# GroupNorm averages over channel groups: 32x32 transposes and row sums on VectorE in place of matmuls with an averaging matrix

**Profile.** How to read it: one execution, slowest core, us unless ns; L and a number is a source line. 1 busy time by engine, 2 the same in 40 slices (tenths; PEclk the granted TensorE clock), 3 DMA queues, 4 the chain that set the end, 5 groups by cost and what they waited for, 6 DMA issues and landing times.

```text
span 1966.6 us, 58923 instructions
## 1 busy us (share of the span) xinstructions
PE 1906.7 (97%) x21198; PEld 1704.2 (87%) x21198; DVE 1549.0 (79%) x2425; ACT 1262.0 (64%) x2179; POOL 1067.2 (54%) x1261
## 2 busy tenths in 40 slices
PE   1999999999999999999999999999999999999997
PEld 1888888888888888888888888988888988888986
DVE  6878778877788878887878878888788887888754
ACT  1666666666666666666666666666666666666663
POOL 4555555555555455555555555555555555555551
PEclk9999999999999999999999999999999999999999
DMA  7366666666666666666666666666666666666633
GB/s 247 109 212 212 220 219 209 221 210 223 219 209 211 220 224 216 212 209 222 224 214 212 211 222 224 211 213 211 224 213 218 215 213 224 211 212 219 216 113 132
DMA packets 237424, 411.68 MB, mean 209 GB/s; under 512 B 7648, under 2 KB 237280, under 8 KB 237408
## 3 DMA queue, kind: packets, MB, share of 16 engines
q1 hardware_dynamic: 237408, 411.47, 62.0%
HBM read 205.92 MB, written 205.52 MB: 209 GB/s over the span
## 4 chain that ended last, share of the span: by engine, by line
PE 96%; DVE 2%; issue 1%; ACT 1%; ACTq 0%; SPq 0%; POOL 0%; DMA 0%; DVEq 0%; POOLq 0%
PE f_bank L765 10%; PE y_banks L765 10%; PE y_banks L766 9%; PE ft_banks L814 9%; PE y_banks L767 9%; PE f_bank L766 9%; PE f_bank L767 9%; PE even_bank L829 6%; PE even_bank L830 6%; PE even_bank L831 6%; PE odd_bank L831 3%; PE odd_bank L829 3%; PE odd_bank L830 3%; DVE stats L571 1%; PE small_bank L783 1%
## 5 line engine op out<-in xcount | busy, mean ns | idle before, releaser
L347 POOL TENSOR_TENSOR x_lo<-x_ring,x_hi 128x448 fp32r<-128x448 f32 x896 | 936.3, 1065 | 764.2 <-ACT x_hi L467 759.8
L698 DVE SCALAR_TENSOR_TENSOR x_ring<-y_banks,bfuse,x_ring 128x896 f32 (+3 forms) x512 | 522.2, 1030 | 227.7 <-PE y_banks L767 227.7
L571 DVE BATCH_NORM_STATS2 stats<-x_ring 128x6 f32 (+1 forms) x896 | 512.8, 613 | 2.1 <-DMA x_ring<-in_x_dram 2.1
L467 ACT ACTIVATE x_hi<-x_ring 128x448 fp32r (+1 forms) x896 | 462.8, 566 | 0.0
L829 PE MATMUL even_bank<-band_hi,ft_hi 128*128 128x96 f16 (+3 forms) x3136 | 407.5, 203 | 0.0
L830 PE MATMUL even_bank<-band_lo,ft_hi 128*128 128x96 f16 (+3 forms) x3136 | 405.4, 202 | 0.0
L831 PE MATMUL even_bank<-band_hi_down,ft_lo 128*128 128x96 f16 (+3 forms) x3136 | 403.5, 201 | 0.0
L829 PEld LDWEIGHTS even_bank<-band_hi,ft_hi 128*128 128x128 f16 x3136 | 296.8, 98 | 91.3 <-issue 91.3
L689 DVE SCALAR_TENSOR_TENSOR ft_lo<-ft_hi,ft_banks 128x896 f16<-128x896 f16 x224 | 241.7, 1079 | 169.2 <-ACT ft_hi L484 169.2
L765 PE MATMUL f_bank<-x_hi,wn_hi 128*128 128x448 f32 (+1 forms) x896 | 351.4, 392 | 5.4 <-POOL wn_lo L382 5.4
L765 PE MATMUL y_banks<-o_hi,wfuse_hi 128*128 128x448 f32 x898 | 350.0, 390 | 5.8 <-DVE o_lo L682 2.9
(11 more groups left out here) (109 smaller groups left out, 2978.9 us busy)
## 6 DMA issues: line engine op xcount, KB each, us to landing
x_ring<-in_x_dram SPq DMA_DIRECT2D x224, 896.0 KB, 6.2
out_dram<-x_ring SPq DMA_DIRECT2D x224, 896.0 KB, 4.5
wconv_raw<-in_L_conv_W_conv_dram SPq DMA_DIRECT2D x1, 256.0 KB
wfuse_raw<-in_L_conv_W_fuse_dram SPq DMA_DIRECT2D x1, 128.0 KB
bfuse<-in_L_conv_b_fuse_dram SPq DMA_DIRECT2D x2, 0.5 KB
taps_row<-in_L_conv_wck_dram SPq DMA_DIRECT2D x2, 0.0 KB
taps_row<-in_L_conv_bck_dram SPq DMA_DIRECT2D x2, 0.0 KB
bconv<-in_L_conv_b_conv_dram SPq DMA_DIRECT2D x1, 0.5 KB
```

What stands on the lines that cost most here:

```text
L347: pool.tensor_tensor(x_lo[:, s, t, 0:CHUNK], x_ring[:, t, bass.ds(at, CHUNK)], x_hi[:, s, t, 0:CHUNK].bitcast(F32), ALU.subtract).then_inc ...
L467: nc.scalar.activation(x_hi[:, small_slot(j), t, 0:CHUNK], x_ring[:, t, bass.ds(at, CHUNK)], ACT.Copy).then_inc(xh_ready, 1)
L571: ins = nc.vector.bn_stats(stats[:, t, bass.ds(BN * k, BN)], x_ring[:, t, bass.ds(at, CHUNK)])
L698: ins = nc.vector.scalar_tensor_tensor(xs, y_pair[:, :, lo:hi], bfuse[:, h:h + 1], xs, ALU.add, ALU.add)
```

**Timings so far.**

- median of 3 runs: 1967.09 us (1966.94 to 1969.62)
- the profiled execution, its own time: 1968.43 us, span 1966.6 us
- busy share: TensorE matmul, VectorE, ScalarE, GpSimd: 97%, 79%, 64%, 54%
- share of the chain that ended last: TensorE, VectorE: 96%, 2%
- granted TensorE clock, mean: 0.998 of full speed
- one image (one pass of the seven steps): 59.3 to 59.4 us
- small chained VectorE operations at the start of the kernel (L595 to L599), from one start to the next: 0.19 to 0.25 us
- matmuls with 448 columns back to back, from one start to the next: 0.20 to 0.21 us

**Task.**

```python
def _gn(v, G=32, eps=1e-5):                      # v: (32, 512, 56, 56), 16 channels to a group
    g = v.reshape(B_, G, C_ // G, H_, W_)
    m = jnp.mean(g, axis=(2, 3, 4), keepdims=True)
    s = jnp.var(g, axis=(2, 3, 4), keepdims=True)
    return ((g - m) / jnp.sqrt(s + eps)).reshape(v.shape)

def conv(x):                                     # CM = 128 middle channels
    f = relu(einsum('nchw,oc->nohw', x, W_conv) + b_conv)
    g = relu(x.mean((2, 3)) @ W_conv.T + b_conv)
    kern1 = (g * wk + bk) * wck + bck            # 5x5 taps for each image and channel
    kern2 = (g * wk2 + bk2) * wck2 + bck2        # 3x3 taps, dilation 2
    y1 = einsum(dw_conv(f, kern1), W_fuse) + b_fuse
    y2 = einsum(dw_conv(f, kern2), W_fuse) + b_fuse
    return concatenate([y1, y2], axis=1)

out = x + conv(_gn(x))
```

**Change tried.** The two averages of an image (over channel mean and variance, and over the squared deviation of the channel means) were one matmul each with a 128x128 averaging matrix, `group_avg`. Now VectorE transposes a 128x32 tile in blocks of 32x32, sums each 16 neighbours along the rows, writes the sums back 16 times each, transposes again, and scales. The four operations wait for one another through a semaphore. The values lie in the first 8 (or 4) of the 32 columns. `norm_deviations` moves from the beginning of step 4 to the end of step 3, right behind `norm_channels`; `norm_variance` stays where it was in VectorE's order. TensorE's two matmuls and their waits go, as does the making of the matrix on GpSimd.

```diff
-            def average_channels(n):
-                pe.wait_ge(chan_ready, n + 1)
-                nc.tensor.matmul(small_bank[:, 0:2 * CT], group_avg[:, :], chan[:, :, :],
-                                 start=True, stop=True).then_inc(grp_done, 1)
-            def average_deviations(n):
-                pe.wait_ge(dev2_ready, n + 1)
-                nc.tensor.matmul(small_bank[:, VAR_AT:VAR_AT + CT], group_avg[:, :], dev2[:, :],
-                                 start=True, stop=True).then_inc(grp_done, 1)
...
+            def group_average(square, n, k):
+                small(nc.vector.transpose(turned[:, :], square), n, k)
+                small(nc.vector.tensor_reduce(group_sums[:, :], turned[:, :].rearrange("p (g e) -> p g e", e=CPG),
+                                              AX.X, ALU.add), n, k + 1)
+                small(nc.vector.tensor_copy(
+                    turned[:, :].rearrange("p (g e) -> p g e", e=CPG),
+                    group_sums[:, :].rearrange("p (g a) -> p g a", a=1).broadcast_to([P, SQUARE // CPG, CPG])), n, k + 2)
+                small(nc.vector.transpose(spread[:, :], turned[:, :]), n, k + 3)
 
             def norm_deviations(n):
-                dve.wait_ge(grp_done, 2 * n + 1)
-                small(nc.vector.tensor_copy(grp[:, :, :], small_bank[:, 0:2 * CT].rearrange("p (t s) -> p t s", s=2)),
-                      n, 1)
+                group_average(chan_square[:, :], n, 2)
+                small(nc.vector.tensor_scalar(grp[:, :, :], spread[:, 0:2 * CT].rearrange("p (t s) -> p t s", s=2),
+                                              1.0 / CPG, None, ALU.mult), n, 6)
                 nc.vector.tensor_tensor(dev[:, :], chan[:, :, 0], grp[:, :, 0], ALU.subtract).then_inc(dev_ready, 1)
 
             def norm_variance(n):
-                dve.wait_ge(grp_done, 2 * n + 2)
-                nc.vector.scalar_tensor_tensor(var[:, :], small_bank[:, VAR_AT:VAR_AT + CT], EPS, grp[:, :, 1],
-                                               ALU.add, ALU.add).then_inc(var_ready, 1)
+                dve.wait_ge(dev2_ready, n + 1)
+                group_average(dev_square[:, :], n, 7)
+                small(nc.vector.tensor_scalar(var[:, :], spread[:, 0:CT], 1.0 / CPG, EPS, ALU.mult, ALU.add), n, 11)
+                nc.vector.tensor_tensor(var[:, :], var[:, :], grp[:, :, 1], ALU.add).then_inc(var_ready, 1)
...
-                if norms and j == NORM_FROM:
-                    norm_deviations(n + 1)
                 rest_of_band(even_bank, EVEN, even_split(g))
...
                 if norms and j == NORM_FROM - 1:
                     norm_channels(n + 1)
+                    norm_deviations(n + 1)
                 if norms or j + CONV_LEAD < GROUPS:
                     rest_of_ft(g + CONV_LEAD, j + CONV_LEAD)
```

More of the change, by code:

```diff
@@ L44 @@
 BN = 6
-VAR_AT = 2 * CT
-NORM_STEPS = 1
+NORM_STEPS = 11
+SQUARE = 32
 NORM_FROM = 4
@@ L121, in build @@
         ident = sb("ident", [P, P])
-        group_avg = sb("group_avg", [P, P])
         ones = sb("ones", [P, P])
@@ L129, in build @@
         stats = sb("stats", [P, CT, GROUPS * BN])
-        chan = sb("chan", [P, CT, 2])
+        chan_square = sb("chan_square", [P, SQUARE])
+        dev_square = sb("dev_square", [P, SQUARE])
+        turned = sb("turned", [P, SQUARE])
+        group_sums = sb("group_sums", [P, SQUARE // CPG])
+        spread = sb("spread", [P, SQUARE])
         grp = sb("grp", [P, CT, 2])
         dev = sb("dev", [P, CT])
-        dev2 = sb("dev2", [P, CT])
         var = sb("var", [P, CT])
@@ L161, in build @@
         small_bank = banks("small_bank")
+        chan = chan_square[:, 0:2 * CT].rearrange("p (t s) -> p t s", s=2)
+        dev2 = dev_square[:, 0:CT]
         def band_view(b):
@@ L190, in build @@
         stats_done = sem("stats_done")
-        chan_ready = sem("chan_ready")
-        grp_done = sem("grp_done")
         dev_ready = sem("dev_ready")
@@ L319, in _ @@
             pool.memset(place[:, :, :], 0.0).then_inc(masks_zeroed, 1)
-            pool.memset(group_avg[:, :], 1.0 / CPG).then_inc(masks_zeroed, 1)
             pool.memset(x_ring[:, :, 2 * HW - SEAM:2 * HW], 0.0).then_inc(seam_zeroed, 1)
@@ L324, in _ @@
             pool.memset(band_f32[:, :, :], 0.0).then_inc(bands_zeroed, 1)
-            pool.wait_ge(masks_zeroed, 3)
+            pool.wait_ge(masks_zeroed, 2)
             pool.affine_select(out=ident[:, :], in_=ident[:, :], compare_op=ALU.not_equal, fill=1.0,
@@ L334, in _ @@
                 pool.wait_ge(place_ready, half + 1)
[L336 to L341, removed]
             def split_x(g, j, at, tiles=range(CT)):
@@ L562, in _ @@
             nc.vector.memset(even_bank[:, :], 0.0).then_inc(seam_zeroed, 1)
+            nc.vector.memset(chan_square[:, :], 0.0)
+            link(nc.vector.memset(dev_square[:, :], 0.0))
             dve.wait_ge(place_ready, 2)
@@ L640, in norm_channels @@
                     ins = nc.vector.bn_aggr(chan[:, t, :], stats[:, t, :])
-                ins.then_inc(chan_ready, 1)
+                small(ins, n, 1)
+            def group_average(square, n, k):
[6 more added lines that the diff above has]
+                small(nc.vector.transpose(spread[:, :], turned[:, :]), n, k + 3)
             def norm_deviations(n):
-                dve.wait_ge(grp_done, 2 * n + 1)
-                small(nc.vector.tensor_copy(grp[:, :, :], small_bank[:, 0:2 * CT].rearrange("p (t s) -> p t s", s=2)),
-                      n, 1)
+                group_average(chan_square[:, :], n, 2)
+                small(nc.vector.tensor_scalar(grp[:, :, :], spread[:, 0:2 * CT].rearrange("p (t s) -> p t s", s=2),
+                                              1.0 / CPG, None, ALU.mult), n, 6)
                 nc.vector.tensor_tensor(dev[:, :], chan[:, :, 0], grp[:, :, 0], ALU.subtract).then_inc(dev_ready, 1)
             def norm_variance(n):
-                dve.wait_ge(grp_done, 2 * n + 2)
-                nc.vector.scalar_tensor_tensor(var[:, :], small_bank[:, VAR_AT:VAR_AT + CT], EPS, grp[:, :, 1],
-                                               ALU.add, ALU.add).then_inc(var_ready, 1)
+                dve.wait_ge(dev2_ready, n + 1)
+                group_average(dev_square[:, :], n, 7)
+                small(nc.vector.tensor_scalar(var[:, :], spread[:, 0:CT], 1.0 / CPG, EPS, ALU.mult, ALU.add), n, 11)
+                nc.vector.tensor_tensor(var[:, :], var[:, :], grp[:, :, 1], ALU.add).then_inc(var_ready, 1)
             def norm_reciprocal(n):
@@ L769, in _ @@
             pe.wait_ge(params_loaded, 16 * 13)
-            pe.wait_ge(masks_ready, 3)
+            pe.wait_ge(masks_ready, 2)
             nc.tensor.matmul(small_bank[:, 0:KC], ones[0:1, :], taps_row[:, :], start=True, stop=True)\
@@ L779, in _, with conv_in @@
             ins.then_inc(setup_mm, 1)
-            def average_channels(n):
-                pe.wait_ge(chan_ready, n + 1)
-                nc.tensor.matmul(small_bank[:, 0:2 * CT], group_avg[:, :], chan[:, :, :],
-                                 start=True, stop=True).then_inc(grp_done, 1)
-            def average_deviations(n):
-                pe.wait_ge(dev2_ready, n + 1)
-                nc.tensor.matmul(small_bank[:, VAR_AT:VAR_AT + CT], group_avg[:, :], dev2[:, :],
-                                 start=True, stop=True).then_inc(grp_done, 1)
-            def conv_in(g, j, first_of=None, between=None):
+            def conv_in(g, j, first_of=None):
                 width, s = CHUNK, small_slot(j)
@@ L804, in conv_in @@
                                 (x_hi[:, s, t, 0:width], x_lo[:, s, t, 0:width]), t == 0, t == CT - 1)
-                    if between is not None and t == 0:
-                        average_deviations(between)
                 ins.then_inc(f_done, 1)
@@ L845, in step @@
                 g = group_no(n, j)
-                norm = j == NORM_FROM and not final
                 more = not (final and j + CONV_LEAD >= GROUPS)
@@ L852, in step @@
                 if more:
-                    conv_in(lead, j + CONV_LEAD, n + 1 if j + CONV_LEAD == GROUPS else None, n + 1 if norm else None)
+                    conv_in(lead, j + CONV_LEAD, n + 1 if j + CONV_LEAD == GROUPS else None)
                 fuse(g, 0)
@@ L860, in step @@
                 fuse(g, 1)
-                if j == NORM_FROM - 1 and not final:
-                    average_channels(n + 1)
             def image(n, final):
@@ L866, in image @@
                     step(n, j, final)
-            average_channels(0)
-            average_deviations(0)
             conv_in(0, 0, 0)
```

**Predicted.** It took TensorE, 97% busy, to bound the kernel; a net 1.1 us more per image, TensorE's 1.0 us gain included, made 31 x 1.1 = 34 us, about 2001 us. It predicted 2000 us, range 1978 to 2022.

**Outcome.** Change in run time: +1.8%.

The changed kernel takes 2003.41 us (median of 5 runs, 2002.71 to 2003.91) against 1967.36 us of the kernel before in the same runs: ratio 1.018, 95% interval 1.0166 to 1.0194. It is slower by 36.0 us.

The account below looks back on a forecast made before the run.

Parts of the forecast that it names:

- the two products cost it 1.0 us an image: TensorE's two averaging matmuls and waits: removing them saves 0.39, 0.55 and 0.09 us per image, 32 us in all.
- the best case: Small operations follow in about 0.1 us, ScalarE and GpSimd find slack, TensorE keeps its gain: 1937 us; chance of faster 0.12.
- Two chains of about 1.2 us: On VectorE, each average becomes six dependent small operations, 0.19 to 0.25 us from start to start, 1.2 us per chain.
- `var` near 987.8: The variance on VectorE waits for both chains and ends at about 987.8 us instead of 985.80.
- The Newton step at 988.7: GpSimd's Newton step, behind the variance and reciprocal, starts near 988.7 us instead of 986.91, 1.75 us later.
- `fuse` of step 5 at 996.8: On TensorE, it waits for o_lo through a chain without slack: near 996.8 instead of 995.69, 1.1 us later.
- Each chain's length counts in full, so twice in an image: Each 0.1 us on a chain's length counts twice per image, 6 us in the time.
- the shorter waits of step 4: TensorE's waits at fuse and the transposes of step 4 lie within the 1.1 us delay of step 5.
- its own sum: Total of the prediction: 31 images x 1.1 us = 34 us more, about 2001 us.

**Why the time rose by 36 us, and what the prediction had right and wrong.**

The main cause: in every image VectorE now makes two chains of six dependent small operations (1.24 and 1.20 us) in place of two matmuls, ahead of values that TensorE needs; the group variance `var` is ready 2.18 us later. TensorE was freed of 1.0 us an image, but comes to wait for operations that ScalarE, GpSimd and VectorE keep in program order behind the two chains. Two paths lead there. The longer one runs from `var` over the scaled weights `wn` to the `o_lo` of step 5 and makes `fuse` 1.15 us late. The shorter one is VectorE's own queue, which both chains lengthen: it brings the first `add_y` of step 4 and with it the second `fuse` of that step 0.61 us late, and lies within the first. An image takes 60.54 us instead of 59.45.

The table gives, for one image of each kernel, the start of GpSimd's Newton step, of the last `o_lo` of step 5 on VectorE, and of `fuse` of step 5 on TensorE, all in us after `bn_aggr` started at the end of step 3.

| kernel | Newton step | `o_lo`, step 5 | `fuse`, step 5 | `fuse` against before, x31 | time against before |
|---|---|---|---|---|---|
| before | 5.68 | 13.05 | 14.46 | | |
| changed | 7.45 | 14.81 | 15.61 | +35.7 | +36.0 |
| changed, without the second average | 6.52 | 13.89 | 14.69 | +7.1 | +5.7 |
| changed, without the first average | 6.72 | 14.09 | 14.89 | +13.3 | +11.9 |
| before, without the products and averages | 5.86 | 13.22 | 14.02 | -13.6 | -15.5 |
| changed, `wn_hi` behind `ft_hi` on ScalarE | 7.44 | 13.44 | 15.08 | +19.2 | +21.0 |

From the Newton step to `o_lo` there are 7.36 or 7.37 us in the first five rows: that chain (`wn` on GpSimd; `wn_hi`, `x_hi`, `ft_hi` on ScalarE; `ft_lo`, `add_y`, `o_lo` on VectorE) has no slack in it. Before, 1.41 us lay between `o_lo` and `fuse`, and 0.80 us where `fuse` waits, so the slack was 0.61 us. What goes beyond it is paid: the Newton step comes 1.77 us later, of which 1.16 are left. (The sixth column counts the shift of `fuse`, the seventh whole runs; the two differ by up to 2 us.) Only the last row breaks the chain, by taking `wn_hi` out of ScalarE's order ahead of `ft_hi`.

Point by point:

- **TensorE bounds the kernel, and the two products cost it 1.0 us an image: right as a cost, wrong as a gain to be had.** The prediction put 32 us for it if nothing else came to wait, and gave 1937 us as the best case. With the products and both averages away, VectorE's small operations as few as before, the kernel took 1952.45 us, 15.5 us less than before: `fuse` of step 4 started 0.97 us earlier, but in step 5 only 0.44 us, held by `o_lo`. The chain over `wn` was within 0.61 us of binding already, and in this kernel 0.18 us of that went because VectorE waits for the end of `bn_aggr` ahead of `ft_lo`, which the kernel before does not (`ft_lo` starts 1.08 us after `bn_aggr` instead of 0.86). With the Newton step where it was before, TensorE could have kept 0.61 us an image, 19 us in all (an estimate from this slack). So 1937 us was out of reach without a shorter chain.
- **Two chains of about 1.2 us, and `var` near 987.8 where it had been 985.80: right.** Measured were 1.24 and 1.20 us and, on the same clock, 987.98. The small operations follow at 0.20 to 0.25 us, and little of it comes from their 4 to 32 elements. "VectorE: DVE Perf Modes" of the Trainium skill (section "Rules for kernel authors") says of chained operations to minimize their count, not their semaphores; the trace agrees as to the count, as what follows a transpose of 32 columns starts 0.23 to 0.25 us after it and a subtraction of 4 columns still takes 0.16 us. No run here left semaphores out.
- **The Newton step at 988.7, `fuse` of step 5 at 996.8, 1.1 us later: right.** Measured were 988.68, 996.84 and 1.15 us, by the period of an image 1.09 us.
- **Each chain's length counts in full, so twice in an image, and the shorter waits of step 4 lie within the last: right for the sum.** Without four operations of the second chain the kernel took 1972.97 us, without four of the first 1979.24 us, 30.4 and 24.2 us less than the changed kernel, for 0.9 us of operations left out of each image. But the chain over `wn` is only the last link of the 36 us. With `wn_hi` moved behind `ft_hi` that link is gone and the kernel still took 1988.33 us, 21 us more than before. There the waits of step 4 are left: `fuse` for `o_lo`, which the first chain delays; the transposes for `f_pair`, which ScalarE makes behind the root of `var`; the second `fuse` for `add_y`. The prediction named the first two. The third ends last: it makes the second `fuse` 0.61 us late in each image, 19 of the 21 us, and VectorE's own queue alone brings it about.
- **VectorE's fuller time costs nothing where it has room, and costs time in step 4.** Twelve further dependent operations in each image of the kernel before (transposes and row sums whose results nothing reads), put into steps 1 and 2, where VectorE had room, brought its busy time to 49.8 us of an image (49.6 in the changed kernel) and left the time at 1967.84 us against 1967.92. In the changed kernel the two chains lie where it had only 1.42 us to spare ahead of the first `add_y` of step 4: VectorE is busy for 9.61 of the 9.99 us from `bn_aggr` on, and `add_y` starts 0.69 us later than before.
- **The forecast of 2000 us was 3.4 us low.** Of this, 1.2 us lie between its own sum, 1967.1 + 34.1 = 2001.2 us, and the round 2000. Another 0.9 us lie ahead of the first image's convolution, where no other work covers the two chains. The rest was not split up.

What stays open: no run kept both averages on VectorE and shortened the waits of step 4 too (by `add_y` ahead of the statistics, say), so how much of TensorE's 1.0 us could be kept was not tried.

**What to carry to other kernels.**

When work leaves the bounding engine, price the latency of the value that it makes, not only the two engines' busy time: follow the value through every engine's program order to the next instruction that the bounding engine waits for, and compare the delay with the slack there (here 0.61 us against 1.8 us). The same slack also caps what freeing the bounding engine can give. Where a value will be late, an in-order engine should get what doesn't need it first: one instruction moved on ScalarE gave back 15 us. What then bound was the queue of the engine that had got the work: look not only at its busy share of an image (79% before) but at the room it has in that step.

**What the runs showed of the hardware.**

A VectorE copy of 128x32 fp32 from two columns took 0.18 us while GpSimd was idle, and 0.40 to 0.90 us where it started beside GpSimd's subtraction of two SBUF tiles; it ended 0.04 to 0.05 us after the subtraction in the three cases looked at. Block transposes (0.20 us) and row sums (0.19 us) that started beside the same subtraction kept their length. Most of these cases come from the kernel before with two spare chains added to each image: transpose, row sums, copy, transpose, scale and subtract, on tiles that nothing else reads. Of the six operations the copies alone show this spread (engine, count, durations in ns: least, median, most):

```profile
L693 DVE STREAM_TRANSPOSE spare_turned<-spare x62: 193/196/198, 72.7 to 1876.2; 128x32 f32<-128x32 f32 x62
L694 DVE TENSOR_REDUCE spare_sums<-spare_turned x62: 185/186/188, 72.9 to 1876.4; 128x2 f32<-128x32 f32 x62
L695 DVE COPY spare_turned<-spare_sums x62: 428/723/903, 73.1 to 1876.6; 128x32 f32<-128x32 f32 x62
```

In the changed kernel the same copy stayed at 181 to 183 ns in all 64 cases:

```profile
L646 DVE COPY turned<-group_sums x64: 181/182/183, 34.8 to 1912.6; 128x32 f32<-128x32 f32 x64
```

"SBUF — State Buffer" of the Trainium skill (section "Who interferes with whom") says that VectorE and GpSimd hold one pair of SBUF ports in turn, each for a whole instruction, that copies can need it, and that row sums never do. The trace agrees for both, with 723 ns as the median of the copies and 186 ns of the row sums. The longer copies cost time where they delayed `ft_lo` beyond its slack: the kernel with these spare chains took 1979.52 us, 12 us more than before, and 1967.84 us, no more than before, with row sums in place of the copies and of the two last operations of each chain.
